# A two-layer GNN: the map of destination rows in dense ticks, and the second layer's update right behind its messages

## The edit

The 14 groups of map writes leave the SRC ticks. They go into the first 13 dense ticks, one group each, and the last of these (the last dense tick of the gap) takes two. `MSG0` becomes tick 57, and `UPD0` tick 57 + 16 = 73. So that the update may overlap the last messages, its buffers are the messages' own, taken in the order in which they come free, its loads wait for each of these, and the load of a group's sums (and of its x1 rows) stands two ticks behind that of its h1T. The wait for the stores of x1 moves from the messages to the update. The fallback for unsorted keys is changed to suit it (left out here).

```diff
-    msg = len(first + gap + second) + 4
-    return kinds, [], len(first), msg, msg + n_edge_groups + 6
+    msg = len(first + gap + second) + 2
+    return kinds, [], len(first), msg, msg + n_edge_groups + 2
...
-    MEET1 = MSG0 + NG + 6
+    MEET1 = MSG0 + NG + 3
     TICKS = max(UPD0 + NG + 7, NQ + 9)
+    SLOTS = {}
+    for q in range(NQ):
+        if kinds[q] == DENSE and len(SLOTS) < NG - 1:
+            SLOTS[q] = [len(SLOTS)]
+    SLOTS[max(SLOTS)].append(NG - 1)
...
-        UA = [UT[0][:], UT[1][:], SUM[0][:], SUM[1][:]]
-        UHT = [HTD[0][:], HTD[1][:], VT[0][:], VT[1][:]]
+        UA = [MMASK[(NG + k) % 4] for k in range(4)]
+        UHT = [MT[(NG + k) % 4] for k in range(4)]
...
         def update_sync(sp, t):
             i, n, there = update(t)
-            if not there:
-                return
-            if n == 0:
-                sp.wait_ge(msum_done, NG)
-            if n >= 4:
-                sp.wait_ge(um_done, i - 3)
-            sp.dma_start(UA[n % 4], sum_d[1, i]).then_inc(ua_in[n % 4], 16)
-            if n >= 4:
-                sp.wait_ge(uy_mm, i - 3)
-            sp.dma_start(UHT[n % 4], ht_d[i]).then_inc(uh_in[n % 4], 16)
-            if n >= 4:
-                sp.wait_ge(uy_done, i - 3)
-            sp.dma_start(UZ[n % 4][:], group_rows(zd_d, i * GR)).then_inc(uz_in[n % 4], 16)
+            if there:
+                if n == 0:
+                    for k in range(2):
+                        sp.wait_ge(htd_stored[k], 16 * (NG // 2))
+                        sp.wait_ge(zd_stored[k], 16 * (NG // 2))
+                if n >= 4:
+                    sp.wait_ge(uy_mm, i - 3)
+                else:
+                    k = NG - 4 + n
+                    sp.wait_ge(msum_done, k + 1)
+                    sp.wait_ge(msg_stored[k % 4], 16 * (k // 4 + 1))
+                sp.dma_start(UHT[n % 4], ht_d[i]).then_inc(uh_in[n % 4], 16)
+            i, n, there = update(t, 2)
+            if there:
+                if n >= 4:
+                    sp.wait_ge(um_done, i - 3)
+                else:
+                    sp.wait_ge(msum_done, NG - 3 + n)
+                sp.wait_ge(msum_stored[n % 4], ring4(n))
+                sp.dma_start(UA[n % 4], sum_d[1, i]).then_inc(ua_in[n % 4], 16)
+                if n >= 4:
+                    sp.wait_ge(uy_done, i - 3)
+                else:
+                    sp.wait_ge(mt_done, NG)
+                sp.dma_start(UZ[n % 4][:], group_rows(zd_d, i * GR)).then_inc(uz_in[n % 4], 16)
...
-                if is_kind(s, SRC):
-                    n = number(s)
-                    if s == 0:
+                for n in SLOTS.get(s, ()):
+                    if n == 0:
                         pool.wait_ge(ready, 1)
                         pool.wait_ge(slots_cleared, 16)
                     if n >= 2:
-                        pool.wait_ge(slots_set[n % 2], t.at(lambda q: ring(q, 16 * G) - 16 * G))
...
+                        pool.wait_ge(slots_set[n % 2], 16 * G * (n // 2))
+                    pool.tensor_copy(MX[n % 2][:], LIX[:, n * G:(n + 1) * G]).then_inc(map_index_done, 1)
+                    pool.tensor_copy(MV[n % 2][:], ROW[:, n * G:(n + 1) * G]).then_inc(map_index_done, 1)
+                    pool.wait_ge(map_index_done, 2 * (n + 1))
```

More of the change, by code:

```diff
@@ L96, in gnn_program @@
     MEET = src_span + 1
-    MEET1 = MSG0 + NG + 6
+    MEET1 = MSG0 + NG + 3
     TICKS = max(UPD0 + NG + 7, NQ + 9)
+    SLOTS = {}
[3 more added lines that the diff above has]
+    SLOTS[max(SLOTS)].append(NG - 1)
+    assert max(SLOTS) < min(q for q in range(NQ) if kinds[q] == DST)
     LAST_DST = max(q for q in range(NQ) if kinds[q] == DST)
@@ L585, in sums_sync @@
                 sp.wait_ge(targets[layer], NG * 32)
+                if layer == 1:
+                    sp.dma_start(MSUM[(NG - 2) % 4], sum_d[1, NG - 2]).then_inc(targets[layer], 16)
+                    sp.dma_start(MT[(NG - 1) % 4], sum_d[1, NG - 1]).then_inc(targets[layer], 16)
+                    sp.wait_ge(targets[layer], NG * 32 + 32)
         def sums_pe(pe, layer):
@@ L622, in sums_vector @@
                 dve.wait_ge(sums_done[layer], NG)
+                if layer == 1:
+                    dve.wait_ge(targets[layer], NG * 32 + 32)
+                    dve.memset(MMASK[(NG - 1) % 4], 0.0).then_inc(sums_done[layer], 1)
+                    dve.wait_ge(sums_done[layer], NG + 1)
         def setup_vector(dve):
@@ L775, in step @@
                             sp.wait_ge(h1_stored[k], stored(k, SRC))
-                            sp.wait_ge(zd_stored[k], 16 * (NG // 2))
                         sp.wait_ge(et_done, NG)
@@ L811, in meet1 @@
                     sp.wait_ge(msg_stored[n], 16 * ((NG - n + 3) // 4))
-                    sp.wait_ge(msum_stored[n], 16 * ((NG - n + 3) // 4))
+                sp.wait_ge(msum_done, NG - 1)
+                for n in (NG - 5, NG - 4, NG - 3):
+                    sp.wait_ge(msum_stored[n % 4], ring4(n))
                 sums_sync(sp, 1)
-            run(sp, step, -3, TICKS, loops, {0: lambda: leaders_sync(sp), MEET: meet, MEET1: meet1})
+            run(sp, step, -3, TICKS, loops, {0: lambda: leaders_sync(sp), MEET: meet, MEET1 + 1: meet1})
         @block.gpsimd
@@ L854, in step @@
                     if n >= 2:
-                        pool.wait_ge(slots_set[n % 2], t.at(lambda q: ring(q, 16 * G) - 16 * G))
-                    pool.tensor_copy(MX[n % 2][:], LIX[:, bass.ds(t.at(lambda q: number(q) * G), G)]).then_inc(map_index_done, 1)
-                    pool.tensor_copy(MV[n % 2][:], ROW[:, bass.ds(t.at(lambda q: number(q) * G), G)]).then_inc(map_index_done, 1)
-                    pool.wait_ge(map_index_done, t.at(lambda q: 2 * count(q, SRC)))
+                        pool.wait_ge(slots_set[n % 2], 16 * G * (n // 2))
+                    pool.tensor_copy(MX[n % 2][:], LIX[:, n * G:(n + 1) * G]).then_inc(map_index_done, 1)
+                    pool.tensor_copy(MV[n % 2][:], ROW[:, n * G:(n + 1) * G]).then_inc(map_index_done, 1)
+                    pool.wait_ge(map_index_done, 2 * (n + 1))
                     take_waits(pool)
```

## The program it belongs to

```python
# x: 50000 x 128 nodes; src, dst: 12500 edges, sorted by dst; e: 12500 x 128
h = relu(layernorm(x))
u = segment_sum(h[src], dst) + segment_sum(e, dst)
x = x + layernorm(relu(u @ W1 + b1) @ W2 + b2 + h) * gamma + beta      # layer 0
h = relu(layernorm(x))
m = silu(concat(h[src], e) @ mw1 + mb1)
a = segment_sum(m, dst)
x = x + h + silu(concat(h, a) @ uw1 + ub1) @ uw2 + ub2                 # layer 1
```

## The kernel as it stood

| | before |
|---|---|
| median of three runs | 1247.26 us |
| profiled execution, its time / its span | 1251.65 / 1249.4 us |
| granted TensorE clock, mean | 0.821 |
| VectorE busy | 989.4 us (79%) |
| ScalarE busy | 851.3 us (68%) |
| TensorE busy | 804.4 us (64%) |
| GpSimd busy | 745.7 us (60%) |

### Its profile

One profiled execution on the slowest core, in us unless ns is written; L12 is line 12 of the kernel. 1 busy time (PEld: TensorE's weight loads), 2 busy tenths in 40 slices (PEclk: granted clock), 3 DMA queues, 4 the chain that ended last, 5 costly groups with the idle time before them and its releaser, 6 DMA issues. The chain is left out here.

```text
span 1249.4 us, 14237 instructions
## 1 busy us (share of the span) xinstructions
PE 804.4 (64%) x3728; PEld 514.5 (41%) x3728; DVE 989.4 (79%) x2425; ACT 851.3 (68%) x1948; POOL 745.7 (60%) x808
## 2 busy tenths in 40 slices
PE   1211333333448998898998755888868778899900
PEld 1111222222225675565565523454544445556600
DVE  3676987878999889999999999999999998752100
ACT  0356686657789878999999878888877777552100
POOL 5788887887347756777777104777771000555674
PEclk9855666556669999999999857799998878999955
DMA  5467454535342323443433426476774365776631
GB/s 154 105 163 210 142 151 140 188 126 191 118 152 89 100 105 108 146 161 110 168 136 104 162 103 205 158 240 250 248 274 159 135 208 189 229 232 220 241 99 43
DMA packets 77614, 201.84 MB, mean 162 GB/s; under 512 B 20429, under 2 KB 23366, under 8 KB 77532
## 3 DMA queue, kind: packets, MB, share of 16 engines
q1 hardware_dynamic: 57596, 174.99, 41.6%
q0 software_dynamic: 19936, 25.93, 7.6%
HBM read 110.54 MB, written 96.64 MB: 166 GB/s over the span
## 5 line engine op out<-in xcount | busy, mean ns | idle before, releaser
L927 ACT ACTIVATE work<-x_in,minus_mean_rstd,rstd 128x128 f32<-128x128 f32 x588 | 234.9, 482 | 122.0 <-DVE minus_mean_rstd L1221 122.0
L844 POOL DMA_INDIRECT x_in<-in_x,gather_index x196 | 225.3, 1149 | 61.8 <-issue 61.8
L1148 PE MATMUL ps<-h1T,UW 128*128 128x512 f32 x224 | 133.6, 733 | 161.6 <-DVE h1T L1311 161.6
L1000 ACT ACTIVATE h<-x,minus_mean_rstd,rstd 128x128 f32<-128x128 f32 x588 | 234.7, 484 | 0.0
L948 ACT ACTIVATE work<-work,minus_mean_rstd,rstd 128x128 f32<-128x128 f32 x588 | 234.3, 482 | 0.0
L287 DVE BATCH_NORM_STATS2 stats<-x_in 128x6 f32<-128x256 f32 x336 | 141.1, 423 | 40.3 <-DMA x_in<-in_x,gather_index 40.3
L897 POOL DMA_INDIRECT msg_h<-h_dst_scratch,gather_index x98 | 125.3, 1278 | 29.3 <-issue 29.3
L1148 PEld LDWEIGHTS ps<-h1T,UW 128*128 128x128 f32 x224 | 48.9, 240 | 220.3 <-DVE h1T L1311 180.8
L983 ACT ACTIVATE silu<-ps,UB 128x896 f32<-128x896 f32 x56 | 56.2, 1003 | 121.0 <-PE ps L1148 103.2
L877 POOL DMA_INDIRECT map_value<-slot_of_node_scratch,map_index x98 | 114.7, 1170 | 33.0 <-issue 33.0
L861 POOL DMA_INDIRECT slot_of_node_scratch<-map_value,map_index x98 | 116.9, 1193 | 27.8 <-issue 27.8
(11 more groups left out here) (131 smaller groups left out, 1465.3 us busy)
## 6 DMA issues: line engine op xcount, KB each, us to landing
x_in<-in_x SPq DMA_DIRECT2D x56, 448.0 KB, 4.6
out<-y SPq DMA_DIRECT2D x56, 448.0 KB
same_key_row<-same_key_scratch SPq DMA_DIRECT2D x22, 448.0 KB, 6.4
sumT_scratch<-sumT SPq DMA_DIRECT2D x22, 448.0 KB, 6.1
uT<-sumT_scratch SPq DMA_DIRECT2D x22, 448.0 KB, 4.6
e_in<-in_e SPq DMA_DIRECT2D x14, 448.0 KB, 5.4
eT_scratch<-hidden SPq DMA_DIRECT2D x14, 448.0 KB, 3.7
vT_scratch<-vT SPq DMA_DIRECT2D x14, 448.0 KB, 4.0
```

The source lines that it names most:

```text
L844: pool.indirect_dma_start(out=X[(s + 3) % 4][:, u, :], out_offset=None, in_=x, in_offset=bass.IndirectOffsetOnAxis(ap=IX[n % 2][:, u:u + 1 ...
L927: ins = act.activation(W[s % 4][:, u, :], X[s % 4][:, u, :], ACT.Relu, bias=nb[:, 0, u:u + 1], scale=rs[:, 0, u:u + 1])
L1000: ins = act.activation(H1[q % 2][:, u, :], Z[q % 4][:, u, :], ACT.Relu, bias=nb[:, 2, u:u + 1], scale=rs[:, 2, u:u + 1])
L1148: ins = pe.matmul(PS[0][:, lo:hi], UW[:, 0, :], flat(HT[number(s - 5) % 2])[:, lo:hi], start=True, stop=True)
```

## Expected

GpSimd was taken to bound the source ticks and, by queued scatters, the end. The update's move 57 us, plus the map's 15, less 5 for late sums, gave 67 us: about 1181 us, range 1158 to 1212.

## Timing with the edit

New time over old: 0.9755, so faster.

The changed kernel takes 1217.01 us (median of four runs, 1213.03 to 1220.06) beside 1246.44 us before: ratio 0.9755, 95% interval 0.971 to 0.98. It is faster by 29.4 us, where 67 us had been forecast, and lies outside the range of 1158 to 1212 us. The profiled executions, 1249.4 and 1211.8 us of span, are 37.6 us apart: the one before is the slowest of its four (1251.65 us), the one after among the two fastest of its four (1214.06 us), so the traces show some 8 us more than the medians.

What follows compares the result with a forecast made beforehand.

Steps and rivals of the forecast that it cites:

- the direction: Sign of the whole change: faster, chance 0.94; within 0.5% 0.03; slower 0.03.
- the tail: After the last dense y: add and store (some 6 us), one group of seven scatters (10 us), drain of 11 us.
- both allowances: 15 us gained by moving map writes into the gap, and 5 us lost by loading the sums close to their product.
- Five dense ticks become ticks shared with an update: Updates beside dense work: about five dense ticks become shared ticks, 5 x 2.2 = 11 us, last dense y at about 1165 us.
- The map's move: Five of fourteen write groups move into the four-dense-tick gap, where GpSimd idles 25.0 and 7.8 us: 15 us gained.
- Half: Share counted of the at most 32.8 us from the gap, as GpSimd enters destination ticks with a backlog: 15 us.
- The sums loaded close to their use: Sums loaded only two steps after h1T, close to the product that uses them: 5 us allowed as loss.
- the way to a slower kernel: Sums land some 5 us late in each of 14 TensorE-bound ticks; without first-stretch gain, near 1255 us; slower 0.03.

## Looking back

### Why the prediction was wrong: the direction and the tail held, both allowances were mis-sized

Ticks are numbered by VectorE and timed by its addition `x_beta`, one for each tile; a tick's length is the time from the `x_beta` ahead of it to its own. A shared tick holds dense work and an update, or dense work and a message. The profiled executions end at 1249.4 us before and 1211.8 us after.

The main cause of the measured gain is the tail. Before, the last updates ran without dense work beside them, in steps of 6.0 us of VectorE's timeline, faster than GpSimd's 10.4 us for a group of scatters, so scatters queued and GpSimd worked alone at the end. Now the last update's addition comes 5.7 us ahead of the last dense y (1176.44 against 1182.12 us), and the updates run beside dense work in steps of 13.4 us, longer than a group of scatters. From the last dense tile's y to the end it was 95.9 us, and is 29.7 us. With the map's writes put back into the source ticks and the update alone moved, the kernel takes 1220.9 us (ratio 0.978, interval 0.9735 to 0.9824); with both 1217.0 us (0.9755, 0.971 to 0.98). So the update's move carries the gain by itself; between the two no difference can be told. The Trainium skill says, in "Perfetto Trace Analysis", section "Optimization Strategy", that where the most-contended engine changes over time, interleaving the regimes may improve performance. The trace agrees, with 66.2 us less behind the last dense y, of which the stages ahead gave back 28.6 us.

**The tail: right.** The prediction had about 27 us behind the last dense y (the last update's add and store, one group of scatters, the drain), and the trace has 29.7 us. It also said that the scatters no longer queue, and at the end they don't: GpSimd waits 2.97 us for rows ahead of its last but one group.

**Five dense ticks become ticks shared with an update, 2.2 us more each, 11 us in all: the size of a tick held once the sums came early.** With the load of each group's sums moved two ticks earlier the shared ticks 78 to 82 take 13.4 to 13.5 us, as the shared ticks of the kernel before did.

**The map's move, forecast at 15 us, half of the 32.8 us for which GpSimd idled in the gap: mis-sized, it measured 1.5 us.** That GpSimd holds up the source ticks was right: where two of them follow each other the tick took 21.0 to 21.5 us before (ticks 8, 13 and 18), and takes 13.9 to 15.1 us now, so that tick 28 comes 25.4 us earlier. The step that failed is that the five late groups of writes fill GpSimd's idle time of 25.0 and 7.8 us in the gap. GpSimd works in program order, and in it the gather for the first destination tile, which waits for ScalarE, stands ahead of four of these groups: the wait is still there, at 26.26 us, and the writes come after it. The read of the map must follow the last write, and the gather for tick 31 follows the read, so VectorE stood 20.6 us in tick 31, and 1.5 us of the lead were left at tick 55. "Half" was a guess; laying the groups out in GpSimd's order in the gap would have shown it. With only nine of the fourteen groups written, the 33.5 us of tick 31 became 13.1 us, 25.6 us of lead stayed to tick 55, and the kernel took 1198.8 us (ratio 0.9613).

How long the writes take on the chip doesn't show in GpSimd's rows alone: the read of the map waited 2.75 us behind the last row of a write. The Trainium skill says, in "Perfetto Trace Analysis", section "DMA Instruction — SWDGE (GPSIMD)", that the end which the profiler reports for such a DMA is the end of descriptor generation, and not of the data's movement. The trace agrees by these 2.75 us.

**The sums loaded close to their use, an allowance of 5 us: mis-sized.** The load stands two ticks behind the load of h1T in the sync engine's program, and the prediction had even named its late landing as the way to a slower kernel, as a wait of some 5 us in each of 14 ticks (which is about 1260 us by its own numbers, not 1255: 1247 us, less 57, plus 70). The wait came, but of 1.3 to 2.8 us and in the first six ticks alone. It was a closed loop: load of the sums, update product, ScalarE's silu of the update, ScalarE's first step of the next tile, the sync engine's wait for that step ahead of its next load of x, and behind it the next load of the sums: 15.7 us from one load of sums to the next, where 13.4 us is what the work needs. The loop ends by itself at tick 83, when no x is left to load. With the sums loaded two ticks earlier the kernel took 1202.3 us (ratio 0.964, interval 0.9607 to 0.9672): some 14 us by the ratios (0.0115 of 1247 us), 11.1 us by the traces.

**The barrier: not in the sum.** The prediction didn't count the second barrier of the fallback for unsorted keys. With these inputs its body is skipped, but its waits are not. It moved from 20 ticks behind the start of the messages to 17, and VectorE then stood 5.9 us in tick 75 until TensorE had finished the last message's product. With the early sums and no barrier the kernel took 1193.0 us, with the early sums alone 1202.3 us; tick 75 fell from 19.2 to 13.2 us, which is 6 of these 9 us. The other 3 us are about what executions of one kernel differ by (1191.4 to 1194.6 us without the barrier).

**The first message: not in the sum.** The messages start two ticks earlier, and their first rows can be gathered only once the last destination tile's h is stored, for which GpSimd waited until 754.3 us (755.9 us before): 1.6 us earlier, and not two ticks. TensorE waited 9.85 us for them in the trace after; tick 62 took 15.9 us, where it was 11.3 us before, 4.6 us lost. No run tried this one; it is read from the trace alone.

Put together on the profiled executions (the forecast's 67 us less than 1247.3 us are 1180 us, not 1181), the last dense y had been expected at about 1155 us (1165 us, less 15, plus 5) and came at 1182.1 us, 27 us late. The map was 13.5 us short, the first message cost 4.6 us, the barrier 5.9 us, and the loop 11.1 us by the traces (ticks 77 to 82 took 95.8 us, and 84.6 us with the early sums), 6.1 us over its allowance: 30 us. Some 2 us came back: the ticks that became shared cost 8.7 us in sum, where 11 had been forecast. They are 3.3 us in ticks 63 to 74 (the messages start two ticks earlier), and 23.3 us in ticks 77 to 82, less the loop's 11.1; behind tick 82 the changed kernel was 6.8 us faster, as the long tick at the update's start, tick 83 before (17.2 us), is now tick 77 (17.6 us). The rest is rounding.

### What to carry to other kernels

Idle time of an in-order engine is free only for work that stands ahead of what the engine waits for; put the work in program order, not in the wait's place on the time axis, and see what comes behind it. When a stage is moved closer to another, look at every wait that was long satisfied before: a load set two ticks nearer to its use cost about 14 us here, and a barrier whose body is skipped, three ticks nearer to the messages, about 6 us. And where a stage ends alone, faster than the engine that drains it, moving it beside other work can pay though the total work is the same: the update moved alone brought the kernel from 1248.3 to 1220.9 us.

### What the runs showed of the hardware

A prefetch that is issued by an engine with its own waits can settle into a steady period longer than any engine's work in it: 15.7 us from load to load, while the same ticks take 13.4 us with the load earlier. The time from issue of the 448 KB of sums to the product that needed them was 7.35 and 7.13 us there; the page's median of issue to landing for such loads is 5.6 us. And a wait ahead of a branch that isn't taken can be put down by the profile to another engine: 5.87 us that were the barrier's stood as a wait for ScalarE's h. TensorE's clock differed between kernels in the same ticks: through the ticks with the loop the changed kernel had it at 1.00, and the kernel with the map's writes back in the source ticks at 0.93 in the mean, with stretches at 0.50 in which the update's product took up to 5.0 us instead of 3.2 us.
